# One token tile of six computed with the whole expert table in place of gathers, in turns of three groups

## The chip, the cores and the metric

The kernel runs on one core of one Trainium2 chip. The metric is the device time of one execution in microseconds (us), lower is better. All arithmetic is in fp32, except for the bf16 pieces of one bias row.

## The reference, cut to what matters

64 sequences of 85 tokens with 128 features pass five stages, each but the first added to the stream `h` after a layer norm: a token projection (A), a linear attention over X X^T (A), a product-key expert lookup (T and U, the part that is changed), a causal linear attention (L) and eight dense experts with routing (M).

The lookup scores each token against 2 x 128 keys per head and keeps the best 8 pairs of each of 8 heads. So 64 of 16,384 table rows belong to a token:

```python
w_down = w_down_embed[indices]            # indices = a * 128 + b, 64 a token
w_up = w_up_embed[indices]
x = jnp.einsum('nd,nhkd->nhk', q_tok, w_down)
x = jax.nn.gelu(x)
vals = x * jax.nn.softmax(best_s, axis=-1)
out = jnp.einsum('nhk,nhkd->nd', vals, w_up)
```

The dense experts compute `gelu(gelu(x @ w1[e] + b1[e]) @ w2[e] + b2[e])` for all 8 experts and sum them with gates.

## The kernel before, in words

Three sequences make a group (255 tokens, 21 groups; one sequence is left over and goes first). A group's tokens are packed into two tiles of 128 tokens, so there are 43 tiles. Each engine runs its own instruction list, written out by hand in `step`; semaphores alone tie the engines together. `run_steps` (L318) calls `step` once a group, and a step works on four groups at once: A and the scores of group s+1, the lookups of group s, L of group s-1, the experts of group s-2.

- GpSimd does nothing but gather (L448, L457): 64 indirect DMAs a tile, each fetching for every token one table row of 1 KB (the down half and the up half side by side). They land in `ring`, four units of 16 columns. A unit is gathered anew once TensorE has summed it (`u_sum`), and a tile's gathers start once its indices are there (`t_idx`).
- For each unit VectorE multiplies the down halves with the query and sums (`unit_dots`, L1207: two products of 1024 and two sums), ScalarE takes the gelu (`unit_gelu`) and scales the up halves (`unit_scale`, 16 instructions), TensorE adds them into `bank_u` with the identity (`unit_sum`, L528, four products of 512 columns).
- TensorE computes the scores (`t_scores`, L518), and everything of A, L and M. The dense experts (`experts`, L665) have 24 uses a group: expert e's hidden half 0, expert e-1's output, expert e's hidden half 1, and so on. The uses alternate between the banks `X[0]` and `X[1]`, so a use waits for ScalarE to have emptied the bank of the use before the last. All weights (`w1_s`, `w2_s`, 4 MB) stay in SBUF.
- VectorE finds the best keys (`t_best`, `t_pairs`, `t_decode`), normalises, masks and divides, and accumulates the experts' output.

One fp32 product stands in the trace as two matmul records and two weight loads, a transpose as one record.

## Time and profile before

| what | value |
|---|---|
| time, median of 3 runs | 3662.67 us (3661.31 to 3663.68) |
| the profiled execution: its own time, its span | 3662.9 us, 3661.1 us |
| TensorE (PE) busy | 2688.4 us, 73% |
| VectorE (DVE) busy | 2339.4 us, 64% |
| ScalarE (ACT) busy | 1982.6 us, 54% |
| GpSimd (POOL) busy | 2635.9 us, 72% |
| mean granted TensorE clock | 0.802 of 2.4 GHz |
| moved by DMA | 379.28 MB, mean 104 GB/s |

Busy time is the time in which an engine has an instruction in work; the waits and the issuing between instructions are not in it. A matmul record's span holds the array's latency too, so the distance between the starts of two records tells more than its length.

### The profile page before, as it was taken

The page shows a single profiled execution, that of the slowest core. Times are in us where ns is not written, and L with a number is a line of the kernel's source. Part 1 is how long each engine was busy: PE and PEld are TensorE (multiplying, and loading weights), DVE is VectorE, ACT ScalarE, POOL GpSimd, SP SyncE. Part 2 cuts the span into 40 slices and gives each one's busy share as a digit, 9 for nine tenths or more (in the row PEclk, how much of TensorE's full clock was granted, in tenths as well). Part 3 has the DMA queues.
Part 4 walks back from the last instruction along what each step waited for, and adds up shares of the span by engine and source line. Part 5 has one row for each costly group of instructions (what it writes and reads, how often), then busy time and mean ns, then how long its engine had stood idle before and what let it go on. Part 6 is the DMA issues. An engine that isn't in the chain of part 4 may idle for free.

```text
span 3661.1 us, 45179 instructions
## 1 busy us (share of the span) xinstructions
PE 2688.4 (73%) x10631; PEld 1685.2 (46%) x10631; DVE 2339.4 (64%) x8457; ACT 1982.6 (54%) x5053; POOL 2635.9 (72%) x2772
## 2 busy tenths in 40 slices
PE   4455768777787877777687777778777787877588
PEld 2132535454454545445454544545454454545366
DVE  4456666666767666676766666676656667676643
ACT  1334555555556555555656555565655555565554
POOL 3777777777777777777777777777777777777740
PEclk7567778877888887888888778888887788888788
DMA  3233333343333334343434344333433334343320
GB/s 98 82 106 109 107 108 107 110 112 107 110 105 110 106 109 110 107 110 106 109 106 110 106 111 110 106 109 106 110 108 110 110 107 110 106 110 106 107 64 3
DMA packets 155414, 379.28 MB, mean 104 GB/s; under 512 B 50602, under 2 KB 66860, under 8 KB 154924
## 3 DMA queue, kind: packets, MB, share of 16 engines
q0 software_dynamic: 135168, 358.12, 35.4%
q1 hardware_dynamic: 20012, 19.10, 1.7%
q14 instruction: 216, 1.77, 0.2%
q8 instruction: 18, 0.29, 0.0%
HBM read 368.62 MB, written 2.79 MB: 101 GB/s over the span
## 4 chain that ended last, share of the span: by engine, by line
POOL 65%; issue 23%; PE 8%; ACT 2%; DVE 1%; DMA 1%; POOLq 0%; SPq 0%; DVEq 0%; ACTq 0%
POOL ring L457 65%; PE bank_x L680 1%; PE bank_u L534 1%; PE bank_x L676 1%; PE bank_s L525 1%; PE bank_l L610 1%; PE bank_l L618 1%; PE bank_l L606 1%; ACT ring L861 1%; DMA ring<-in_table_dram,idx 0%; ACT ht L922 0%; PE bank_l L572 0%; PE bank_l L585 0%; DVE xu L1219 0%; ACT vx L810 0%
## 5 line engine op out<-in xcount | busy, mean ns | idle before, releaser
L457 POOL DMA_INDIRECT ring<-in_table_dram,idx x2752 | 2633.4, 957 | 892.5 <-issue 890.0
L861 ACT ACTIVATE ring<-ring,vu 128x128 f32<-128x128 f32 (+1 forms) x2752 | 820.8, 389 | 86.5 <-DVE vu L1230 86.5
L534 PE MATMUL bank_u<-ring,ident 128*128 128x512 f32 (+1 forms) x1376 | 745.0, 692 | 108.1 <-ACT ring L861 108.1
L1216 DVE TENSOR_TENSOR ring<-ring,bank_q 128x1024 f32<-128x1024 f32 (+1 forms) x344 | 404.1, 1216 | 568.7 <-DMA ring<-in_table_dram,idx 509.1
L676 PE MATMUL bank_x<-z3t,w_s 128*128 128x255 f32 (+1 forms) x1408 | 438.2, 446 | 207.1 <-ACT ht L922 207.1
L922 ACT ACTIVATE ht<-bank_x,b_s 128x255 f32<-128x255 f32 (+1 forms) x704 | 289.1, 463 | 420.6 <-PE bank_x L676 418.7
L534 PEld LDWEIGHTS bank_u<-ring,ident 128*128 128x128 f32 (+1 forms) x1376 | 305.5, 228 | 450.8 <-issue 321.1
L676 PEld LDWEIGHTS bank_x<-z3t,w_s 128*128 128x128 f32 x1408 | 294.6, 222 | 312.5 <-ACT ht L922 230.4
L1219 DVE TENSOR_REDUCE xu<-ring 128x8 f32<-128x1024 f32 (+1 forms) x344 | 402.1, 1210 | 0.0
L680 PE MATMUL bank_x<-ht,w_s 128*128 128x255 f32 (+1 forms) x1408 | 357.2, 399 | 21.9 <-ACT ht L922 21.9
L680 PEld LDWEIGHTS bank_x<-ht,w_s 128*128 128x128 f32 x1408 | 280.6, 205 | 77.3 <-ACT ht L922 36.7
L525 PE MATMUL bank_s<-ck,qt_s 128*128 128x512 f32 (+1 forms) x344 | 261.6, 853 | 13.0 <-ACT qt_s L810 13.0
L810 ACT ACTIVATE sc<-bank_s 128x512 f32<-128x512 f32 (+1 forms) x172 | 102.7, 597 | 241.9 <-PE bank_s L526 241.9
L855 ACT ACTIVATE th<-xu 128x16 f32<-128x16 f32 (+1 forms) x172 | 36.9, 215 | 318.0 <-DVE xu L1219 316.7
L572 PE MATMUL bank_l<-av_s,z2t 128*85 128x512 f32 x128 | 101.7, 921 | 137.4 <-ACT vx L810 136.0
L855 ACT ACT_TABLE_LOAD x125 | 160.4, 1283 | 52.0 <-issue 50.1
L927 ACT ACTIVATE eo<-bank_x,b_s 128x255 f32<-128x255 f32 (+1 forms) x176 | 82.3, 467 | 163.4 <-PE bank_x L680 163.4
L1145 DVE MAX8 s<-sc 128x8 f32<-128x128 f32 (+1 forms) x688 | 140.9, 276 | 5.8 <-ACT sc L810 5.4
L525 PEld LDWEIGHTS bank_s<-ck,qt_s 128*128 128x128 f32 (+1 forms) x344 | 91.2, 281 | 99.7 <-issue 60.3
L922 ACT ACT_TABLE_LOAD x103 | 132.1, 1283 | 1.8
L1376 DVE SCALAR_TENSOR_TENSOR acc<-eo,gb,acc 128x85 f32<-128x85 f32 x448 | 110.8, 300 | 27.4 <-ACT eo L927 24.7
L618 PEld LDWEIGHTS bank_l<-vx,sm 85*85 85x85 f32 x1024 | 112.2, 195 | 13.5 <-issue 10.3
(197 smaller groups left out, 3525.2 us busy)
## 6 DMA issues: line engine op xcount, KB each, us to landing
ring<-in_table_dram,idx POOLq DMA_INDIRECT x2752
w_s<-in_w_dram SPq DMA_DIRECT2D x2, 2048.0 KB
x_s<-in_xg_dram SPq DMA_DIRECT2D x21, 191.2 KB, 4.3
out_dram<-acc SPq DMA_DIRECT2D x21, 127.5 KB, 2.9
h1p<-h SPq DMA_DIRECT2D x43, 42.5 KB
h<-h2p SPq DMA_DIRECT2D x43, 42.5 KB
ring<-in_pq_w_dram SPq DMA_DIRECT2D x1, 512.0 KB, 3.7
ring<-in_pkeys_dram SPq DMA_DIRECT2D x1, 512.0 KB, 4.2
```

The lines of the kernel that those rows point to most:

```text
L457: pool.indirect_dma_start(ring[0:rows, u, k, :], None, table, bass.IndirectOffsetOnAxis(ap=idx[0:rows, j, c:c + 1], axis=0)).then_inc(gath ...
L525: mm(S[c % 2][0:rows, :], qt_s[:, 0:rows], ck[:, cols], start=True, stop=False)
L534: ins = mm(U[0:rows, :], ident[0:rows, 0:rows], ring[0:rows, u, 4 * c:4 * c + 4, D:ROW], start=(u == 0 and c == 0), stop=(u == UNITS - 1 a ...
L618: ins = mm(G[odd][0:N, m * (LD + 1):(m + 1) * (LD + 1)], sm[:, odd, m, :], vx[:, b, 2 * m + odd, :], start=True, stop=True)
L676: ins = mm(X[i % 2][:, m * n:m * n + n], w1_s[:, e, k * D:(k + 1) * D], x, start=True, stop=True)
L680: ins = mm(X[i % 2][:, 0:n], w2_s[:, e, m, :], ht[:, e % 2, m, 0:n], start=(m == 0), stop=(m == HB - 1))
L855: act.activation(th[0:rows, :], xu[0:rows, :], ACT.Gelu_apprx_tanh).then_inc(u_th, 1)
L861: ins = act.activation(up, up, ACT.Copy, scale=vu[0:rows, u, k:k + 1])
L922: ins = act.activation(ht[:, e % 2, k, 0:n], X[i % 2][:, m * n:m * n + n], ACT.Gelu, bias=b1_s[:, e, k:k + 1])
L1145: ch.did(dve.max(s8[r, i, :], sc[r, i, :]))
L1216: ch.did(tt(w, w, qrep[r, j, :].unsqueeze(1).to_broadcast([rows, half, D]), ALU.mult))
L1219: sums = dve.tensor_reduce(xu[r, i * half:i * half + half], ring[r, u, i * half:i * half + half, 0:D], AX.X, ALU.add)
```

## The change

- The 21 groups are taken in 7 turns of three: steps D, E and F. Each turn has six tiles. Five are gathered as before (one in D, two each in E and F). The first tile of D is computed **without gathers**, all along D, E and F of the turn, in two halves of 64 table columns b.
- For this tile and a half: `d_x` (L843) multiplies 64 blocks of 128 down rows, turned, with the tile's queries into `X[1]`, four blocks (a chunk) at a time; ScalarE takes the gelu of the chunk into `gs` (`d_gelu`, L1180). `d_w` (L860) builds the tile's weight of every table row: for each of 128 tokens one product of two one-hot matrices over the token's 64 picks, `hot1` (128 columns a) and `hot2` (64 columns b, times the share), which VectorE makes (`d_spots`, L1647) in 16 rounds of 8 tokens. VectorE multiplies each round into `gs` (`d_weigh`, L1662). `d_o` (L878) sums 64 blocks of `gs` times the up rows. `d_add` adds the result to the tile's residual.
- All of `d_x`, `d_w` and `d_o` goes through the one bank `X[1]`. The dense experts have `X[0]` alone, so each use waits for ScalarE to have emptied the use before it.
- The table is streamed from HBM in each turn, 32 chunks of down rows and 32 of up rows (256 KB each), four ahead. The down rows are turned once at the start (`table_turns`): 32 chunks are loaded, transposed by TensorE, copied by ScalarE and stored to HBM.
- The experts' weights no longer stay in SBUF: two experts' weights are held, and ScalarE's queue loads those of expert e+2 (two transfers of 256 KB) after expert e's output.
- `unit_dots` uses one fused multiply-and-sum of 128 elements for each of the unit's 16 columns, with an accumulator read after each. `unit_scale` stands between the experts' uses on ScalarE, four columns after each use.
- Several tiles share SBUF (`kv` and `gram`, `h1` and `h0`, `z3` and `z2`). After the last turn there are three steps without lookups (1 and 2 with L and experts, 3 with experts), where before there were two.

The core of the diff:

```diff
@@ experts on TensorE @@
-                    if not (first(g) and i < 2):
-                        pe.wait_ge(x_out, g * USES + (i - 1))
+                    if not (first(g) and i < 1):
+                        pe.wait_ge(x_out, g * USES + i)
...
-                            ins = mm(X[i % 2][:, m * n:m * n + n], w1_s[:, e, k * D:(k + 1) * D], x, start=True, stop=True)
+                            ins = mm(X[0][:, m * n:m * n + n], w1_b[:, e % 2, k * D:(k + 1) * D], x, start=True, stop=True)
@@ new on TensorE @@
+            def d_x(R, half, lo, hi):
+                for c in range(lo, hi):
...
+                        pe.wait_ge(d_act, R * 33 + half * 17 + c)
+                    pe.wait_ge(d_tab[c % 4], loads(R, half, c))
+                    for q in range(CH):
+                        ins = mm(X[1][:, q * 128:q * 128 + 128], tb[:, c % 4, q, :], qd[:], start=True, stop=True)
+                    ins.then_inc(d_used, 1)
+            def d_w(R, half, lo, hi):
+                for r in range(lo, hi):
+                    pe.wait_ge(d_hot, R * 32 + half * 16 + r + 1)
...
+                        pe.wait_ge(d_dve, R * 34 + half * 17 + r)
+                    o = X[1][:, :].rearrange("p (i n) -> p n i", n=ROUND)
+                    for p in range(ROUND // 2):
+                        ins = mm(o[:, 2 * p, :], hot1[0:64, r % 2, p, :], hot2[0:64, r % 2, p, :], start=True, stop=True)
+                    ins.then_inc(d_even, 1)
+                    pe.wait_ge(d_even, R * 32 + half * 16 + r + 1)
+                    for p in range(ROUND // 2):
+                        ins = mm(o[:, 2 * p + 1, :], hot1[64:128, r % 2, p, :], hot2[64:128, r % 2, p, :], start=True, stop=True)
+                    ins.then_inc(d_ps, 1)
+            def d_o(R, half, lo, hi):
...
+                        ins = mm(X[1][:, 0:D], gs[:, i, :], tb[:, c % 4, q, :], start=(i == 0), stop=(i == HALF - 1))
@@ new on VectorE @@
+            def d_spots(R, half, r):
...
+                tt(hot2[:, r % 2, :, :], iota[:, half * HALF:half * HALF + HALF].unsqueeze(1).to_broadcast(shape2),
+                   cols[:, 1, m].unsqueeze(2).to_broadcast(shape2), ALU.is_equal).then_inc(d_eq, 1)
+                tt(hot1[:, r % 2, :, :], iota.unsqueeze(1).to_broadcast(shape1),
+                   cols[:, 0, m].unsqueeze(2).to_broadcast(shape1), ALU.is_equal)
...
+                tt(hot2[:, r % 2, :, :], hot2[:, r % 2, :, :],
+                   cols[:, 2, m].unsqueeze(2).to_broadcast(shape2), ALU.mult).then_inc(d_hot, 1)
+            def d_weigh(R, half, r):
...
+                g = gs[:, :, r * ROUND:r * ROUND + ROUND]
+                tt(g, g, X[1][:, :].rearrange("p (i n) -> p i n", n=ROUND), ALU.mult).then_inc(d_dve, 1)
@@ unit_dots @@
-                half = UR // 2
-                for i in range(2):
-                    w = ring[r, u, i * half:i * half + half, 0:D]
-                    ch.did(tt(w, w, qrep[r, j, :].unsqueeze(1).to_broadcast([rows, half, D]), ALU.mult))
...
+                for k in range(UR):
+                    w = ring[r, u, k, 0:D]
+                    ins = dve.tensor_tensor_reduce(w, w, qrep[r, b, :], 1.0, 0.0, ALU.mult, ALU.add, xu[r, k:k + 1])
@@ the gathers @@
-            with pool.Fori(1, GROUPS + 1) as g:
-                gather(g * 2 - 1, 0, 128, False)
-                gather(g * 2, 1, 128, False)
+            with pool.Fori(0, TURNS) as R:
+                gather(R * 5 + 1, R * 6 + 1, 2, 128, False)
+                gather(R * 5 + 2, R * 6 + 3, 0, 128, False)
+                gather(R * 5 + 3, R * 6 + 4, 1, 128, False)
+                gather(R * 5 + 4, R * 6 + 5, 0, 128, False)
+                gather(R * 5 + 5, R * 6 + 6, 1, 128, False)
```

TensorE's list at one block of experts, before (bank_x0 and bank_x1 are the two banks; w1_s and w2_s the weights; "waits" names the semaphores):

```order
L676 MATMUL bank_x0<-z3t,w1_s 128x85 [waits x_out]
L676 MATMUL bank_x0<-z3t,w1_s 128x85
L680 MATMUL bank_x1<-ht,w2_s 128x85 [waits x_out]
L680 MATMUL bank_x1<-ht,w2_s 128x85 x3
L676 MATMUL bank_x0<-z3t,w1_s 128x85 [waits x_out]
```

And the same block in the changed kernel's step:

```order
L813 MATMUL bank_x0<-z3t,w1_b 128x255 [waits w_in1,x_out]
L813 MATMUL bank_x0<-z3t,w1_b 128x255
L816 MATMUL bank_x0<-ht,w2_b 128x255 [waits x_out]
L816 MATMUL bank_x0<-ht,w2_b 128x255 x3
L813 MATMUL bank_x0<-z3t,w1_b 128x255 [waits x_out]
```

The output product has moved from the second bank into the first, so each `x_out` is now that of the use just before it.

TensorE's list in step E behind the first scores of L. Before, the turning of the queries (L516) and the weighted sums (L618) came next. Now three rounds of `d_w` stand around them:

```order
L745 MATMUL bank_l1<-qt,kt 85x85 x3
L871 MATMUL bank_x1<-hot2,hot1 128x64 [waits d_dve,d_hot]
L871 MATMUL bank_x1<-hot2,hot1 128x64 x3
L875 MATMUL bank_x1<-hot2,hot1 128x64 [waits d_even]
L875 MATMUL bank_x1<-hot2,hot1 128x64 x3
L871 MATMUL bank_x1<-hot2,hot1 128x64 [waits d_dve,d_hot]
L871 MATMUL bank_x1<-hot2,hot1 128x64 x3
L875 MATMUL bank_x1<-hot2,hot1 128x64 [waits d_even]
L875 MATMUL bank_x1<-hot2,hot1 128x64 x3
L651 MATMUL bank_s0<-ident,q_s 128x128 [waits t_q]
```

Every round waits for VectorE's product of the round before (`d_dve`) and for its one-hot matrices (`d_hot`), and half-way for its own first four products.

VectorE's list in step E behind the norms; before, the experts' accumulation (here L1807) came there at once:

```order
L1666 TENSOR_TENSOR gs<-gs,bank_x1 128x64x8 [waits d_ps]
L1654 TENSOR_TENSOR hot2<-bank_q,cols 128x256
L1656 TENSOR_TENSOR hot1<-bank_q,cols 128x512
L1659 TENSOR_TENSOR hot2<-hot2,cols 128x256 [waits d_eq]
L1807 SCALAR_TENSOR_TENSOR acc<-eo,gb,acc 128x85 [waits m_acc,x_out] x2
L1666 TENSOR_TENSOR gs<-gs,bank_x1 128x64x8 [waits d_ps]
L1654 TENSOR_TENSOR hot2<-bank_q,cols 128x256
L1656 TENSOR_TENSOR hot1<-bank_q,cols 128x512
L1659 TENSOR_TENSOR hot2<-hot2,cols 128x256 [waits d_eq]
```

Four instructions a round are new, 16 rounds in E and 16 in F, and the first of each four waits for TensorE.

## Rows read from the trace of the kernel before

**Rows 1.** The page, part 4: the chain that ended last

```profile
POOL 65%; issue 23%; PE 8%; ACT 2%; DVE 1%; DMA 1%; POOLq 0%; SPq 0%; DVEq 0%; ACTq 0%
```

**Rows 2.** The page, part 5: busy us, mean ns, idle before, releaser

```profile
L457 POOL DMA_INDIRECT ring<-in_table_dram,idx x2752 | 2633.4, 957 | 892.5 <-issue 890.0
...
L1216 DVE TENSOR_TENSOR ring<-ring,bank_q 128x1024 f32<-128x1024 f32 (+1 forms) x344 | 404.1, 1216 | 568.7 <-DMA ring<-in_table_dram,idx 509.1
...
L1219 DVE TENSOR_REDUCE xu<-ring 128x8 f32<-128x1024 f32 (+1 forms) x344 | 402.1, 1210 | 0.0
```

**Rows 3.** Timeline of POOL: start, length; first gather and those of tiles 1, 42

```profile
57.81 1.30 POOL L457 DMA_INDIRECT ring<-in_table_dram,idx  x1 [54.42 <-issue]
...
148.18 0.96 POOL L457 DMA_INDIRECT ring<-in_table_dram,idx  x1 [0.30 <-issue]
...
3449.60 0.94 POOL L457 DMA_INDIRECT ring<-in_table_dram,idx  x1 [0.30 <-issue]
```

**Rows 4.** Windows: span, busy PE, PEld, DVE, ACT, POOL (x count), clock, DMA share, GB/s

```profile
3551.00:3627.00 76.00, 62.76 (x343) 48.95 (x343) 31.27 (x122) 30.47 (x64) 0.00 (x0) 0.87 0.01 3
```

**Rows 5.** Timeline of PE, the last steps: gates spread, last expert

```profile
3550.89 0.40 PE L663 MATMUL bank_l<-gd,ones 3*128 3x24 f32 x2
...
3626.72 0.40 PE L663 MATMUL bank_l<-gd,ones 3*128 3x24 f32 x2 [0.48 <-DVE gd L1357]
...
3652.81 1.02 PE L676 MATMUL bank_x<-z3t,w_s 128*128 128x255 f32 x4
3654.85 1.97 PE L680 MATMUL bank_x<-ht,w_s 128*128 128x255 f32 x8 [1.02 <-ACT ht L922]
```

**Rows 6.** Timeline of ACT, the same place

```profile
3656.86 0.47 ACT L927 ACTIVATE eo<-bank_x,b_s 128x255 f32<-128x255 f32 x1 [2.15 <-PE bank_x L680]
```

**Rows 7.** Timeline of PE, scores and tokens

```profile
1799.89 1.02 PE L525 MATMUL bank_s<-ck,qt_s 128*128 128x512 f32 x2
...
1802.04 1.02 PE L676 MATMUL bank_x<-z3t,w_s 128*128 128x255 f32 x4
1802.90 1.89 PE L680 MATMUL bank_x<-ht,w_s 128*128 128x255 f32 x8
...
1815.05 0.39 PE L478 MATMUL bank_s<-tok_ws,x_s 96*85 96x128 f32 x2
...
1817.90 1.13 PE L676 MATMUL bank_x<-z3t,w_s 128*128 128x255 f32 x4
```

**Rows 8.** Timeline of PE, the small products of A

```profile
1843.08 0.83 PE L487 MATMUL bank_s<-z 85*128 85x128 f32 x6
1843.75 0.73 PE L489 MATMUL bank_s<-mean_col,z 85*128 85x1 f32 x6
...
1844.59 3.64 PE L534 MATMUL bank_u<-ring,ident 128*128 128x512 f32 x8
1848.06 0.83 PE L497 MATMUL bank_s<-wv_s,gram 128*128 128x128 f32 x6
...
1854.33 2.07 PE L563 MATMUL bank_l<-z2t,ak_s 128*128 128x255 f32 x4
```

**Rows 9.** Groups by form: VectorE at 256 and 512, ScalarE at 512, a weight load

```profile
L676 PEld LDWEIGHTS bank_x<-z3t,w_s 128*128 128x128 f32 x1408 | 294.6, 222 | 312.5 <-ACT ht L922 230.4 <-issue 43.0
...
L810 ACT ACTIVATE sc<-bank_s 128x512 f32<-128x512 f32 x168 | 100.3, 597 | 236.8 <-PE bank_s L526 236.8
...
L1283 DVE TENSOR_TENSOR qe<-bank_l,dn 85x256 f32<-85x256 f32 x128 | 48.0, 415 | 2.2
...
L1254 DVE TENSOR_TENSOR qe<-bank_l,mx 85x512 f32<-85x512 f32 x64 | 43.9, 686 | 2.2
```

**Rows 10.** Timeline of DVE: two lookups of 128 elements, a value load between

```profile
1888.21 0.28 DVE L1150 FIND_INDEX8 i<-s,sc 128x8 uint32<-128x128 f32 x1
...
1888.47 0.28 DVE L1150 FIND_INDEX8 i<-s,sc 128x8 uint32<-128x128 f32 x1
```

**Rows 11.** The page, part 6: the issue of a 512 KB load, us to landing

```profile
ring<-in_pkeys_dram SPq DMA_DIRECT2D x1, 512.0 KB, 4.2
```

More of the change, by code:

```diff
@@ new lines, in second, with following, chunk, loads @@
+        def second(R, k):
+            s = order(R, k)
+            return None if k not in "DEF" else (2 * s, 0 if k == "D" else 1, 1)
+        def following(R, k, more):
+            s = order(R, k)
+            if not more or k not in "RDEF":
+                return None
+            return (2 * s + 1, s + 1, 1, 2) if k in "RF" else (2 * s + 1, s + 1, 0, 0)
+        def chunk(R, half, c):
+            return R * (4 * NCH) + half * 2 * NCH + c
+        def loads(R, half, c):
+            return (R * NCH + (half * NCH // 2 + c // 4 + 1)) * 16
@@ new lines, in step @@
+                if k == "F":
+                    sp.wait_ge(t_h2, R * 5 + 4)
+                    unpack(h2, h2p[:, 1, :], 1, unpacked[1])
+                if k in "DEF" and more:
+                    pack(s + 1, NB)
+                if k in "EF":
+                    feed(R, 0 if k == "E" else 1, not more)
+                if k == "1":
+                    sp.wait_ge(t_h2, R * 5 + 1)
+                    unpack(h2, h2p[:, 1, :], 1, unpacked[1])
+                    sp.wait_ge(d_dve, R * 34)
+                    unpack(h2d, hres[:, 3, :], 0, unpacked_d)
@@ L446, in _, with gather @@
             pool.memset(halves[LD:D, 1:2], 1.0).then_inc(consts, 1)
[L448 to L449 removed]
+            def gather(t, turn, j, rows, first):
+                pool.wait_ge(t_idx, turn + 1)
                 for u in range(UNITS):
@@ L796, in step @@
-                if cur:
-                    unit_sum(t0 + 1, 2, rows)
-                if att:
-                    route(s - 1, att)
-                    experts(s - 1, att, 0, 1)
-                if cur:
-                    unit_sum(t0 + 1, 3, rows)
-            run_steps(pe, step)
+                    l_keys(*att, 0)
+                if late:
+                    a_gram_of(s + 1, NB)
+                if tail:
+                    d_x(R, 0, 0, 1)
+                sums(3)
+                if lead:
+                    d_w(R, w, 4, 5)
@@ new lines, in step @@
+                if att:
+                    l_weighted(att[0], 0)
+                if late:
+                    t_scores(late[0], 128)
+                if tail:
+                    d_x(R, 0, 4, 5)
+                if att and att[1] == NB:
+                    l_scores(*att, 1)
+                sums(4)
+                if att and att[1] == NB:
+                    l_weighted(att[0], 1)
+                    l_scores(*att, 2)
+                ex(5, 6)
+                if att and att[1] == NB:
+                    l_weighted(att[0], 2)
@@ new lines, in step @@
+                sums(6)
+                if tail:
+                    d_x(R, 0, 7, 8)
+                if lead:
+                    d_o(R, w, 9, 12)
+                if att:
+                    l_turn_out(*att, h2d if k in "D1" and not first(R) else h2)
+                if lead:
+                    d_o(R, w, 12, 16)
+                sums(7)
+                if tail:
+                    d_x(R, 0, 8, 9)
+                if k == "E":
+                    d_x(R, 1, 0, 3)
+                if att:
+                    route(*att)
+                    experts(*att, 0, 1)
@@ L807, in _ @@
+                if tail:
+                    d_x(R, 0, 9, 10)
+                if k == "E":
+                    d_x(R, 1, 3, 4)
+                sums(8)
+                if k == "E":
+                    d_x(R, 1, 4, 6)
+            all_steps(pe, step)
         @block.scalar
@@ new lines, in step @@
+                if moe:
+                    experts(moe[0], moe[2], 6, 7)
+                if att:
+                    l_out(*att)
+                if late:
+                    if k == "D" and not first(R):
+                        act.wait_ge(t_h2, R * 5)
+                    if k == "E":
+                        act.wait_ge(t_h2, R * 5 + 3)
+                    if k == "F":
+                        act.wait_ge(t_h2, R * 5 + 2)
+                    t_keep(late[2], 2 if k == "F" or k == "R" else 0, 128)
@@ new lines, in step @@
+                hot(5)
+                if att:
+                    l_queries(*att, lc, (2,))
+                weigh(4)
+                hot(6)
+                share(4)
+                for r in range(5, 13):
+                    weigh(r)
+                    hot(r + 2)
+                dots(5)
+                if late:
+                    a_add(s + 1, NB)
+                weigh(13)
+                hot(15)
+                ex(4, 5)
+                share(5)
+                weigh(14)
+                if late:
+                    tc = t_normalise(late[0], late[1], late[2], 128)
@@ new lines, in step @@
+                weigh(15)
+                if att:
+                    l_bounds(*att, lc)
+                    l_mask(att[0], 0)
+                    l_divide(att[0], 0, lc)
+                dots(6, late[0] if late else None)
+                if att and att[1] == NB:
+                    l_mask(att[0], 1)
+                if late:
+                    t_best(late[0], 128, tc, 0, 2)
+                if att and att[1] == NB:
+                    l_divide(att[0], 1, lc)
+                share(6)
```

1077 lines of the change are left out of this document (673 added, 404 removed).

## The prediction

> **What bounds the kernel now.** I read the chain of waits first, the group of the gathers second, the timeline of GpSimd third. The chain lies on the gathers for 65% of the span and on issuing for 23% [rows 1]: GpSimd fetches, waits for nothing but its own issuing (890 of its 892.5 us of idle time), and fetches again [rows 2]. Tile 1 begins at 148.18, tile 42 at 3449.60 [rows 3], so a tile takes 3301.4 / 41 = 80.5 us, and six take 483. Then I asked what stands ready to bound a kernel with fewer gathers. VectorE waits 568.7 us before its dots, nearly all for gathers [rows 2]. TensorE's share of 73% tells little, since the span of a record holds latency. Its price is the distance between starts: 0.112 us for a record of 128 columns behind 128 columns of weights (six in 0.67), 0.43 us for one of 512 columns (eight in 3.47) [rows 8], 0.215 for one of 255 (four in 0.86) [rows 7]. Best of all there is one step in which no gather, lookup, token product or score runs, only L and the experts: it takes 3626.72 - 3550.89 = 75.8 us on TensorE [rows 5], which is busy for 62.8 of 76 at a clock of 0.87 [rows 4]. All sums are against the profiled span of 3661.1; its own time is 3662.9, and the median 3662.67, so 2 us are added at the end.
>
> **What goes.** One tile of six: 80.5 us of GpSimd in each of 7 turns, 564 us in all. If nothing else bound the kernel, a turn would take 5 x 80.5 = 403 us.
>
> **What TensorE gets, in a turn (three steps).**
> - What it had: three times 75.8 = 227. Scores: a chunk is (1802.04 - 1799.89) / 2 = 1.08, so four chunks of two tiles take 8.6 a step; tokens 2.85 [rows 7]; the small products of A 1.5 and 6.3 [rows 8]: 19.2 a step, 58 a turn. Unit sums of five tiles: 20 x 3.47 = 69. Together 354.
> - Dense products: 128 matmuls of `d_x` and 128 of `d_o` are 256 records each, at 0.112 [rows 8]: 29 and 29. `d_w` has 256 matmuls, 512 records of 64 columns behind weights 128 wide. No row has this shape. The nearest are the same weights with 128 columns (0.112) and with 1 column, six of which lie inside 0.84 us with three transposes behind them (under 0.14) [rows 8]: the weights set the pace, and I take 0.112, 57. Together 115.
> - Waits inside the dense work. Half-way through each of 32 rounds TensorE waits for its own four products, about 0.24 us (a row of eight records is 1.97 long where 1.73 is their pace [rows 5, 7]): 8. Ten rounds follow directly on the round before and so wait for VectorE's product, 0.69 [rows 9] and two hand-overs, 1.1 each: 11. Seven chunks of `d_x` follow directly on one before and wait for ScalarE's gelu of 512 columns (nearest row 0.60 [rows 9]), 1.1 each: 8. Together 27.
> - The single bank of the experts. A hidden half whose successor waits for ScalarE costs 3654.85 - 3652.81 = 2.04 instead of 0.86, so 1.18 more; an output 3656.86 + 0.47 - 3654.85 = 2.48 instead of 1.73, so 0.75 more [rows 5 to 7]. A step has seven blocks of hidden, output, hidden (1.93 each) and two uses more: 15.9, so 48 a turn. That ScalarE scales four columns between the uses is hidden by the output product (1.73).
> - What cancels: `d_x` is put where TensorE waits at a step's start. The gather-free step idles 13.2 us [rows 4]; I let dense work and unit sums fill half, 20 a turn.
>
> Sum: 354 + 115 + 27 + 48 - 20 = **524 us** a turn. That is more than the 403 of the gathers and more than the 483 of today. Its ends: everything filled and no wait inside the dense work gives 477; nothing filled, and weights that come late (below), 580.
>
> On the pace of `d_w` and `d_x` a rule speaks against the change. The rows show six different weight sets of 128 columns in 0.67 us, where one load is 0.22 long [rows 8, 9], so loads run beside the products although all use the whole array. The Trainium skill, page "TensorE: Matmul & The Clock Gate", Part 3, says that a weight load overlaps with matmuls in flight only where its row group differs, and `d_w`'s four products all sit in the same half of the rows. By the rule a record would cost 0.22 + 0.11 = 0.33. By this, the trace does not agree, and the sum stays with 0.112.
>
> **VectorE.** A round adds products of 256, 512, 256 and 512 elements: 0.415 + 0.686 + 0.415 + 0.686 = 2.2 [rows 9], so 35 in E and 35 in F. The old unit costs 2 x 1.216 + 2 x 1.210 = 4.85 [rows 2]. The fused dot with its accumulator read is not in the trace; the nearest row is another pair of instructions over 128 elements, 0.26 from pair to pair [rows 10], so 16 make 4.2; with a base as long as the 256-element product (0.415) they would make 6.6. I take no change: -13 to +35 us a turn on an engine that is not the end. That part of the change may not do what it says.
>
> **ScalarE** loses 64 scalings a turn and gains 32 gelus; it has the most room, and is hidden but for the waits above. **SP** waits inside `feed` for all of `d_o`, with a tile's unpacking and the store of the experts queued behind; both are needed a step later.
>
> **Start and end.** The table pass is 64 transfers of 256 KB. At 512 KB in 4.2 us [rows 11] one after the other they take 134; several in flight I put at 84, in part beside the first tile's gathers, which end at 148. The tokens of group 1 are packed only behind it, so tile 1's gathers begin at about 165 instead of 148 (148 to 215). The first turn has neither L nor experts in full and goes by the gathers: 415. After the last gather came 132 us. Now there is one more step of L and experts: 35 for the rest of F, twice 75.8 + 15.9 + 6 = 98, and a last step with experts alone. There an expert waits for the load that was issued after the output but one: 4.2 + 2.04 + 2.48 = 8.7 instead of 3.8, with seven of them and the gates 65. Together 296.
>
> **Total:** 165 + 415 + 6 x 524 - 19 (the last turn has no tokens to prepare) + 296 = 4001, and 2 outside the span: **4003 us**, 9% slower. The turn at which the change would break even is (3661 - 165 - 415 + 19 - 296) / 6 = 467 us. About 0.2% (7 us) is what a measurement of this kernel can tell from no change.
>
> **Rivals.**
> - *The gathers still end it* (faster). GpSimd stays busy at 80.5 a tile because TensorE's waits take in the dense work: 165 + 403 + 6 x 403 + 296 = 3282. It decides this way while TensorE's turn is under 403. For it: the interleaving, and that TensorE is idle for a quarter of the span. Against it: pure pace is already 354 - 40 + 115 = 429. Chance 0.09.
> - *VectorE ends it.* A step is 161 now, less 568.7 / 21 = 27 of waiting for gathers [rows 2], 134. D has one tile less, 114; E and F have 35 more, 169: 452, if all of TensorE's waits are filled. That gives 3570; with a us of waiting in each of 32 rounds 3765. Chance 0.12, half of it below the old time.
> - *The streamed weights come late in every step* (slower still). Loads of e+2 go out after output e and are needed two uses later, in D to F too, beside gathers and table chunks on the same queues: 2.5 us for each of 24 experts more, 585 a turn, 4370. For it: 4.2 us to land [rows 11]; against it: mostly more work stands between. Chance 0.07.
> - *Weight loads don't overlap in `d_x`, `d_w`, `d_o`*: 1024 records at 0.33 give 223 us more a turn, 5340. This is the rule above. Chance 0.01.
> - *The forecast*, TensorE as the end, 3730 to 4340: 0.71.
>
> **The numbers.** The range 3600 to 4360 holds the forecast's own and most of VectorE's case, and leaves out the gathers' and the slowest cases, under 0.2. Faster: 0.09 + 0.06 = 0.15. Within 0.2%: 0.02. Slower: 0.83.
>
> **What would show it.** Right: in the chain, GpSimd falls from 65% to under a quarter and TensorE leads; GpSimd has idle time before a unit's first gather, ended by the unit sum; a turn takes about 524; records of `d_x` and `d_w` lie 0.11 apart at a full clock; nearly every use of the experts' bank is preceded by a wait for ScalarE; the stretch behind the last gather is near 300. Wrong: gathers 1.25 us apart without gaps (first rival); VectorE over 90% busy in E and F (second); waits of the experts' products that end with a DMA (third); starts 0.3 apart (fourth).

## The result, and the profile after

| | before | after |
|---|---|---|
| median of ten runs | 3661.5 us | 5310.9 us |
| ratio, 95% interval | | 1.450 (1.447 to 1.454) |
| profiled execution: own time, span | 3662.9, 3661.1 us | 5288.8, 5287.1 us |
| mean granted clock of TensorE | | 0.755 |
| a turn of three steps | 483 us | 703 us |

The change makes the kernel 45% slower. The direction was forecast, the size was not: 4003 us, and a range from 3600 to 4360.

The page of the kernel after, parts 1, 2 (the row of the clock) and 4 (the beginning of the row by engine):

```profile
PE 4145.6 (78%) x17787; PEld 2827.8 (53%) x17787; DVE 2479.9 (47%) x13238; ACT 2064.9 (39%) x4886; POOL 2206.0 (42%) x2323
...
PEclk7677677777778685887877877867878587787777
...
PE 10%; ACT 2%; DVE 1%; DMA 1%; issue 1%; ACTq 0%; DVEq 0%
```

GpSimd, at 65% of the chain before [rows 1], is gone from it, and TensorE leads. But the chain covers only some 15% of the span: it was followed back from the end and broke off. It can't say what paced the turns, so I went by the groups and the waits. Part 5 of the page (some lines of it):

```profile
L589 POOL DMA_INDIRECT ring<-in_table_dram,idx x2304 | 2203.7, 956 | 2731.9 <-PE bank_u L669 1225.4
...
L813 PE MATMUL bank_x<-z3t,w_b 128*128 128x255 f32 (+1 forms) x1408 | 476.8, 471 | 178.3 <-ACT eo L1257 96.7
L816 PE MATMUL bank_x<-ht,w_b 128*128 128x255 f32 (+1 forms) x1408 | 447.8, 474 | 209.6 <-ACT ht L1252 209.6
...
L1666 DVE TENSOR_TENSOR gs<-gs,bank_x 128x512 f32<-128x512 f32 x224 | 153.9, 687 | 904.4 <-PE bank_x L875 904.4
...
L871 PE MATMUL bank_x<-hot 64*128 64x64 f32 x1792 | 380.1, 379 | 71.4 <-DVE gs L1666 70.5
```

GpSimd's gathers are as long as before, 956 ns against 957 [rows 2], but it now stands idle for 2731.9 us, and the largest part, 1225.4, is ended by a unit sum of TensorE: a place in the ring comes free late. Most of the rest is for indices that come late: in the fifth turn 118.5 us, 98.2 of them in one wait, against 183.9 for unit sums. VectorE waits 904.4 us for the weight products and TensorE 70.5 for VectorE's answer to them, so in the weight rounds TensorE is the slow side. The uses of the experts' one bank wait for ScalarE, 96.7 and 209.6 us.

The timeline of POOL, the first gather of tile 1, of the second, fifth and sixth turn, and the last gather:

```profile
162.05 0.96 POOL L589 DMA_INDIRECT ring<-in_table_dram,idx  x1 [11.94 <-DVE idx L1601]
...
717.31 0.95 POOL L589 DMA_INDIRECT ring<-in_table_dram,idx  x1 [0.30 <-issue]
...
2840.03 0.94 POOL L589 DMA_INDIRECT ring<-in_table_dram,idx  x1 [2.23 <-DVE idx L1601]
...
3543.21 0.94 POOL L589 DMA_INDIRECT ring<-in_table_dram,idx  x1 [2.38 <-DVE idx L1601]
...
4938.00 0.95 POOL L589 DMA_INDIRECT ring<-in_table_dram,idx  x1 [0.30 <-issue]
```

So the forecast's sum can be laid beside the measured one. Start 162 (165 forecast). First turn 717.3 - 162.1 = 555 (415). The next six (4938.0 - 717.3) / 6 = 703 each (524 less the 19 once). End 5287.1 - 4938.0 = 349 (296). The surplus of 1286 us over the 4001 of the span is 140 in the first turn, 1096 in the six, 53 at the end and -3 at the start. Windows of the first turn, of the fifth, of its steps D, E and F, and of 29 us within E (columns as in [rows 4]):

```profile
162.10:717.30 555.20, 436.18 (x1778) 297.81 (x1779) 287.22 (x1631) 203.26 (x542) 304.25 (x320) 0.69 0.39 111
2840.00:3543.20 703.20, 559.15 (x2474) 382.23 (x2474) 344.78 (x1844) 288.30 (x676) 304.72 (x320) 0.77 0.36 105
2895.20:3075.80 180.60, 130.81 (x540) 81.13 (x539) 87.90 (x514) 88.41 (x192) 62.60 (x67) 0.79 0.31 90
3075.80:3338.70 262.90, 217.14 (x984) 153.15 (x983) 130.20 (x680) 99.35 (x238) 127.21 (x135) 0.77 0.39 112
3338.70:3598.40 259.70, 211.02 (x955) 147.91 (x954) 126.58 (x649) 100.52 (x246) 114.94 (x121) 0.77 0.38 109
3173.00:3202.00 29.00, 25.53 (x102) 22.60 (x102) 9.81 (x21) 1.88 (x2) 6.82 (x8) 0.50 0.13 39
```

The last row holds the surprise. TensorE is busy for 25.5 of 29 us, and its granted clock is 0.50 throughout, 1.2 GHz. The stretch holds weight rounds and, between them, four records of another product. The timeline of PE there, and before it a round at full clock:

```profile
3159.92 1.10 PE L871 MATMUL bank_x<-hot 64*128 64x64 f32 x8
3161.08 1.10 PE L875 MATMUL bank_x<-hot 64*128 64x64 f32 x8
...
3177.74 1.97 PE L871 MATMUL bank_x<-hot 64*128 64x64 f32 x8 [0.78 <-DVE gs L1666]
3179.76 1.96 PE L875 MATMUL bank_x<-hot 64*128 64x64 f32 x8
3182.50 1.97 PE L871 MATMUL bank_x<-hot 64*128 64x64 f32 x8 [0.78 <-DVE gs L1666]
3184.53 1.96 PE L875 MATMUL bank_x<-hot 64*128 64x64 f32 x8
3186.42 2.07 PE L698 MATMUL bank_l<-z2t,ak_s 128*128 128x255 f32 x4
```

A round with other work behind it costs 3162.11 - 3159.92 = 2.2 us in the one place (the next product starts at 3162.11) and 3186.42 - 3182.50 = 3.9 in the other. A round with another round right behind it waits 0.78 us for VectorE besides: 3182.50 - 3177.74 = 4.8. From the starts of all records and the clock at them: within a line, records of the rounds come 0.112 us apart at full clock and 0.213 at half, and only 926 of 3091 such pairs (30%) fell at full. Of the dots with every row (L857) it was 1162 of 1559 (75%), of the sum over the table (L887) 98%. Adding up, record by record, how long each kind of work holds TensorE in the fifth turn, and the idle time before it: rounds 103.7 and 10.6 us, dots 39.9 and 14.5, table sum 30.3 and 2.9, experts 122.7 and 52.3, unit sums 75.1 and 5.8, scores 48.8 and 4.1, the rest 138.6 and 53.8. The clock was at half for 317 of 703 us, against 181 of 484 in a stretch of three steps before the change.

### The profile page after: what moved, and what is told of

The parts are those of the page before. It is cut to its first block and busy times, and to the rows that moved or that the text cites. A ratio compares the mean times of both kernels' runs of the same rounds, so it can differ in the third digit from the quotient of the medians.

```text
span 5287.1 us, 64993 instructions
## 1 busy us (share of the span) xinstructions
PE 4145.6 (78%) x17787; PEld 2827.8 (53%) x17787; DVE 2479.9 (47%) x13238; ACT 2064.9 (39%) x4886; POOL 2206.0 (42%) x2323
## 5 line engine op out<-in xcount | busy, mean ns | idle before, releaser
L589 POOL DMA_INDIRECT ring<-in_table_dram,idx x2304 | 2203.7, 956 | 2731.9 <-PE bank_u L669 1225.4
L813 PE MATMUL bank_x<-z3t,w_b 128*128 128x255 f32 (+1 forms) x1408 | 476.8, 471 | 178.3 <-ACT eo L1257 96.7
L816 PE MATMUL bank_x<-ht,w_b 128*128 128x255 f32 (+1 forms) x1408 | 447.8, 474 | 209.6 <-ACT ht L1252 209.6
L1666 DVE TENSOR_TENSOR gs<-gs,bank_x 128x512 f32<-128x512 f32 x224 | 153.9, 687 | 904.4 <-PE bank_x L875 904.4
L1627 DVE CUSTOM_DVE_ANT_0 ring<-ring,bank_q 128x128 f32<-128x128 f32 (+1 forms) x2304 | 492.1, 282 | 58.5 <-ACT bank_q L1103 34.6
L816 PEld LDWEIGHTS bank_x<-ht,w_b 128*128 128x128 f32 x1408 | 315.1, 239 | 338.1 <-ACT ht L1252 289.6
L813 PEld LDWEIGHTS bank_x<-z3t,w_b 128*128 128x128 f32 x1408 | 291.6, 230 | 333.5 <-ACT eo L1257 170.4
L871 PE MATMUL bank_x<-hot 64*128 64x64 f32 x1792 | 380.1, 379 | 71.4 <-DVE gs L1666 70.5
L871 PEld LDWEIGHTS bank_x<-hot 64*128 64x128 f32 x1792 | 342.6, 283 | 165.3 <-issue 104.4
L875 PE MATMUL bank_x<-hot 64*128 64x64 f32 x1792 | 384.1, 382 | 12.9
L857 PE MATMUL bank_x<-qd,tb 128*128 128x128 f32 x1792 | 303.8, 322 | 104.6 <-ACT gs L1185 104.5
L875 PEld LDWEIGHTS bank_x<-hot 64*128 64x128 f32 x1792 | 345.0, 284 | 51.4 <-PE bank_x L871 51.4
L857 PEld LDWEIGHTS bank_x<-qd,tb 128*128 128x128 f32 x1792 | 269.1, 226 | 154.5 <-ACT gs L1185 103.4
L887 PE MATMUL bank_x<-tb,gs 128*128 128x128 f32 x1792 | 226.6, 281 | 18.4 <-DMA tb<-in_table_dram 18.4
L887 PEld LDWEIGHTS bank_x<-tb,gs 128*128 128x128 f32 x1792 | 216.1, 195 | 33.6 <-DMA tb<-in_table_dram 21.9
```

Of the source, the lines that this page charges most:

```text
L589: pool.indirect_dma_start(ring[0:rows, u, k, :], None, table, bass.IndirectOffsetOnAxis(ap=idx[0:rows, j, c:c + 1], axis=0)).then_inc(gath ...
L813: ins = mm(X[0][:, m * n:m * n + n], w1_b[:, e % 2, k * D:(k + 1) * D], x, start=True, stop=True)
L816: ins = mm(X[0][:, 0:n], w2_b[:, e % 2, m, :], ht[:, (2 * e + m // 2) % 3, m % 2, 0:n], start=(m == 0), stop=(m == HB - 1))
L857: ins = mm(X[1][:, q * 128:q * 128 + 128], tb[:, c % 4, q, :], qd[:], start=True, stop=True)
L871: ins = mm(o[:, 2 * p, :], hot1[0:64, r % 2, p, :], hot2[0:64, r % 2, p, :], start=True, stop=True)
L875: ins = mm(o[:, 2 * p + 1, :], hot1[64:128, r % 2, p, :], hot2[64:128, r % 2, p, :], start=True, stop=True)
```

## The experiments

Times are medians of two runs (of three in 3), which lie up to 33 us apart in one kernel. The experiments ran on four chips, on which the kernel before took 3659 to 3666 us, so a difference between two of them is good to some 20 us (an estimate from these). The windows show one turn each; the later turns of one kernel differ among themselves by up to 31 us (649 to 679 in the kernel of 11).

**1. Without the weight rounds.** The bodies of `d_w`, `d_spots` and `d_weigh` are emptied, and the waits on them counted down:

```
 def d_w(R, half, lo, hi):
-    for r in range(lo, hi):
-    ...
+    pass
```

> The changed kernel without its weight rounds: the products of the one-hot rows and the comparisons that make those rows are left out, so the dense token tiles come out wrong; the dots with every row, the sum over the table, the streamed weights and the single expert bank all stay. In the turn from 2895.2 to 3598.4 us of the changed kernel TensorE was occupied 103.7 us by these rounds and idle 10.6 us in them. Theory A (the rounds run at half clock and keep the clock down around them): a turn falls by more than what they hold, 150 to 200 us of 703, the record spacing of the scores and of the experts moves towards full clock, and the kernel takes 4110 to 4410 us. Theory A' (the rounds cost what they hold, nothing around them): 114 us a turn, 4620 us. Theory B (the idle time behind the single expert bank is what costs): the rounds filled waits, so a turn falls by under 60 us, and the time stays over 4950 us.

Measured 4323.7 us. Window of a turn:

```profile
2291.70:2861.50 569.80, 443.04 (x1964) 281.23 (x1963) 283.89 (x1724) 288.34 (x676) 303.83 (x320) 0.83 0.45 129
```

A turn falls from 703.2 to 569.8: the rounds are worth 133 us, of which they hold TensorE for 104 and idle 11. The other 19 lie elsewhere: all other products together hold TensorE for 455.5 us with the rounds and 443.0 without them, and the idle time outside the rounds is 133 and 127 us. The time at half clock falls from 317 to 191 us, that at full clock only from 386 to 379: nearly all that the rounds add is time at half clock. The kernel's time is that of theory A, but the turn fell by 133 us, 140 on the mean of six turns, between A' (114) and A (150 to 200): most of the price is in the rounds themselves, little of it around them.

**2. Without the dense tile.** `d_x`, `d_w`, `d_o` and what serves them are emptied; the table pass stays.

> The changed kernel without its dense tile: dots with every row, weight rounds, sum over the table and the stream of the table's chunks are left out, so one token tile of six comes out wrong; the pass that turns the table, the five gathered tiles a turn, the fused dots, the streamed weights and the single expert bank stay. This prices the rest of the change. Theory A: with 174 us of occupancy and 28 us of idle time gone from a turn and the clock released, a turn is bounded by five tiles of gathers, 5 x 73 = 365 to 400 us, and the kernel takes 3200 to 3450 us. Theory A' (only what the dense products hold goes): 703 - 202 = 501 us a turn, 4090 us. Theory B (the single bank and the streamed weights are what costs): over 4300 us. Theory C (streamed weights come late): the waits for them stay at over 15 us a turn.

Measured 3917.5 us, 7% slower than before although a sixth of the gathers is gone and nothing dense is done. A turn is 502 us (e.g. 2083.9 to 2586.0), the 501 of theory A': only what the dense products hold and idle goes. The kernel's 4090 of that theory was too high mostly because it left out the first turn, which falls too, from 555 to 438 us. So the dense products are not the whole of it, and the base of my sum was in question.

**3. The same with two banks for the experts.** Uses alternate between the banks, as before the change:

```
-                            ins = mm(X[0][:, m * n:m * n + n], w1_b[:, e % 2, ...
+                            ins = mm(X[i % 2][:, m * n:m * n + n], w1_b[:, e % 2, ...
```

> As the kernel without the dense tile, with the experts on two banks again, as before the change (the second bank is free without the dense products); it leaves the dense tile out too. The difference from that kernel is the price of the single bank. My prediction had it at 15.9 us a step, 48 us a turn: if TensorE ends a turn in both, this kernel is 250 to 330 us shorter. If the gathers end a turn of the kernel without the dense tile, both take the same within 40 us, and the price shows in TensorE's idle time only. Theory B wants over 300 us.

Measured 3632.9 us, 285 less, inside the first outcome's 250 to 330, though the gathers end two of the three steps. In a turn the experts held TensorE for 122.4 us with 50.9 idle before; now 106.6 with 19.3: together 47.4, where the forecast had 48. Some of it is hidden in the turns (464 against 502), since the gathers now end steps E and F; the rest shows in the last steps, where from the end of the gathers on 344 us become 260. The clock has a part in that: in the first two steps that only have L and experts it was at half for 44 of 104 and 93 of 121 us with one bank, for 34 of 90 and 24 of 85 with two. The waits of GpSimd in a turn of this kernel, us in total, times, longest:

```profile
POOL ring L585 <- issue: 97.5, 320, 0.3
POOL ring L585 <- DVE idx L1541: 61.5, 1, 61.5
```

Even here GpSimd waits once a turn, for 61.5 us. In step D the dense tile is scored in the place of one whose gathers would run meanwhile; the next gathered tile's indices come only after the step's whole front end. D has one tile of gathers and takes 142.6 us.

**4 and 5. Streamed weights and the scores' bias, undone on top of 3.** First all experts' weights resident, then also the bias rows on 128 partitions:

```
-                            pe.wait_ge(w_in[e % 2], (g * (E // 2) + (e // 2 + 1)) * 32)
+                            pe.wait_ge(w_in[e % 2], E // 2 * 32)
```

```
-        cb3 = below[:, 0:HEADS * EXP].bitcast(BF16)
-        ones3 = below[:, 1280:1280 + 64].bitcast(BF16)
+        cb3 = sb("cb3", [D, 2 * HEADS * EXP], BF16)
+        ones3 = sb("ones3", [128, 128], BF16)
```

> As the kernel without the dense tile and with two banks for the experts (3633 us; one token tile of six left out), with all experts' weights resident again instead of streamed. In it the gathers end steps E and F (160 us each for two tiles of 80.4) and step D takes 142.6 us of which GpSimd waits 61.5. TensorE waited 106.6 us for streamed weights in the whole kernel. Theory C (the waits for the weights lie on the path wherever the gathers do not end the step): they are 5 to 8 us of step D and of each step at the end, so 6 x 6.5 + 3 x 6.5 = 59 us less, 3550 to 3600 us. If other waits take their place: 3620 to 3645 us.

> The same with the scores' bias rows in a tile of 128 partitions again as well; the dense tile is left out. All that is left of the change are five gathered tiles a turn of three steps, the fused dots and the fixed order. Step D scores two tiles: 24 records of scores held 17.6 us where before they would hold 12.9, so 5 us less in each of six D steps: 30 us below the kernel with resident weights, 3515 to 3575 us. A turn then takes 2 x 160.8 + about 131 = 453 us, against the 354 us for everything but the dense products and the bank that my sum had.

Measured 3546.1 and 3508.1 us: 87 and 38 less, each a few us below the range that was expected. Of the 87, 46 us lie behind the last gather (260 become 214). Of the 38, the two profiles show only 22. A turn is then 452 us. With five tiles of 80.5 = 403 of gathers, it is still 49 over them.

**6. Half of the gathers on top of 5.** The loop over a unit's columns goes in twos after the first tile:

```
-                    for k in range(UR):
+                    for k in range(0, UR, 1 if first else 2):
```

> As the kernel without the dense tile, with two expert banks, resident weights and the bias rows on 128 partitions (3508 us, a turn 452 us, of which the gathers' pace sets steps E and F), but only every other gather is made, so that GpSimd needs 40 us for a tile instead of 80; the rows not fetched are stale, the sums wrong. This measures the term of my sum that the gathers have hidden: three steps of everything but the dense products, which I put at 354 us. If the term was right: a turn of 345 to 375 us, 2900 to 3050 us. If the steps' own waits hold TensorE (step D took 131 us with one tile's sums, where my sum had about 109): E and F then take 131 + 14 = 145 each, a turn 420 us, 3290 to 3380 us.

Measured 3331.4 us. A turn begins at 1985.3 and ends at 2422.6:

```profile
1985.30:2422.60 437.30, 350.22 (x1433) 220.52 (x1438) 282.14 (x1713) 252.72 (x631) 152.46 (x160) 0.84 0.21 53
```

437 us with the gathers out of the way, where my sum had 354. This is the second outcome that was named, and the largest single error of the forecast: 83 us a turn. (The mean of six turns is 428.) Record by record, the unit sums hold TensorE 85.4 us and idle 18.7 before them, for ScalarE's scaled rows (forecast: 69 in all); the scores take 42.5 (26); all else, experts, L, tokens and A, 290.7 (259). In all TensorE is busy for 350.2 us and idle for 87.1, and the clock is at half for 143 us.

**7. The bias rows alone.** The edit of 5 in the kernel of 1.

> As the kernel without the weight rounds (4324 us; dense tiles wrong), with the three rows of the scores' bias back in a tile of 128 partitions whose other rows are zero, as before the change, instead of three rows on partitions 96 to 98. Theory D (a product on three rows lets neither its own nor the next weights load beside a running product): a chunk of scores took 1.372 us at full clock in the kernel without the dense tile, 1.074 before; with 24 chunks a turn that is 7 us at full and about 12 at half clock, so 4240 to 4285 us, and the two records of a chunk 0.430 apart instead of 0.533. If the place of the rows makes no difference: 4310 to 4340 us and 0.533.

Measured 4258.3 us, 65 less and inside theory D's range, so 11 a turn (also by the means of six turns, 564 and 553 us). The two runs of the kernel of 1 lie 29 us apart. Timeline of PE, scores at full clock, rows on partitions 96 to 98 (kernel of 1):

```profile
1591.45 1.13 PE L660 MATMUL bank_s<-ck,qt_s 128*128 128x512 f32 x2
1592.51 0.39 PE L661 MATMUL bank_s<-qe_all 3*128 3x512 bf16 x1
1592.83 1.12 PE L660 MATMUL bank_s<-ck,qt_s 128*128 128x512 f32 x2
```

and on 128 partitions (this kernel):

```profile
1563.10 1.02 PE L660 MATMUL bank_s<-ck,qt_s 128*128 128x512 f32 x2
1563.96 0.38 PE L661 MATMUL bank_s<-cb,ones 128*128 128x512 bf16 x1
1564.17 1.02 PE L660 MATMUL bank_s<-ck,qt_s 128*128 128x512 f32 x2
```

A chunk takes 1.38 us against 1.07, and its first two records lie 1.06 / 2 = 0.53 apart against 0.86 / 2 = 0.43. The columns are the same; the product on three rows makes the chunk 0.3 us longer, as theory D had it. That weight loads are the reason is not shown.

**8. Weight products on all 128 rows.**

```
-  mm(o[:, 2 * p, :], hot1[0:64, r % 2, p, :], hot2[0:64, r % 2, p, :], ...
+  mm(o[:, 2 * p, :], hot1[:, r % 2, p, :], hot2[:, r % 2, p, :], ...
```

> The changed kernel with one edit: each weight product contracts all 128 partitions of the one-hot rows instead of 64, so that two tokens' weights are added together and the dense tiles come out wrong; the count and the order of all instructions stay. Theory D (half of the array's rows idle is why the clock stays at half in the rounds although TensorE is busy): the rounds' records go from 0.213 to 0.112 us apart, a turn falls by 40 to 80 us, and the kernel takes 4830 to 5070 us. If the clock goes by something else (narrow products, whatever their rows), nothing changes: 5280 to 5340 us.

Measured 5179.3 us, between both outcomes. 38% of the records' pairs fell at full clock instead of 30%. Full rows alone don't do it.

**9. The same without the wait between the halves of a round** (`pe.wait_ge(d_even, ...)` goes).

> As the kernel whose weight products contract all 128 rows (5179 us; two tokens' weights added, so the dense tiles come out wrong), and without the wait between the two halves of a round, which full rows have no need of. Theory W (the waits inside a round leave TensorE just enough idle time to keep the clock at half in the rounds): with one of two waits gone the rounds run more often at full clock, 20 to 50 us a turn less, 4880 to 5060 us. Theory N (the clock goes by what the products are, not by these waits): only the wait's own time goes, 16 + 16 rounds x about 0.15 us = 5 us a turn, 5140 to 5180 us.

Measured 5102.4 us: 77 less, between both outcomes again. The share at full clock stayed (39%), which speaks for the wait's own time, 77 / 224 rounds = 0.34 us each where I had written 0.24 in the prediction and 0.15 in the expectation. The two kernels ran on different chips, whose kernels before differ by 7 us.

**10. Wider products, 64 rows.** The wide factor on both sides, 128 moving columns:

```
-  mm(o[:, 2 * p, :], hot1[0:64, r % 2, p, :], hot2[0:64, r % 2, p, :], ...
+  mm(X[1][:, p * 128:p * 128 + 128], hot1[0:64, r % 2, p, :], hot1[0:64, r % 2, p, :], ...
```

> The changed kernel with the same number of weight products, still of 64 rows, but each with 128 moving columns instead of 64 (the wider of the two factors on both sides, two tokens in one place, so the dense tiles come out wrong). The dots with every row are products of 128 columns too, came 0.112 us apart at full clock like the weight products, and were three quarters of the time at full clock. Theory N (narrow products do not bring the clock up, though TensorE is busy with them back to back): the rounds now run mostly at full clock although they do twice the work, 0.112 us apart, and a turn falls by 30 to 70 us: 4890 to 5130 us. Otherwise (the clock goes by something else in this stretch, as the waits for VectorE) the spacing stays and the kernel takes 5280 to 5420 us.

Measured 5250.7 us, between both outcomes, with 38% at full clock. Twice the columns cost nothing, and wider products on 64 rows don't bring the clock either.

**11. Both: 128 rows and 128 columns.**

> The changed kernel with weight products of the very shape of the dots with every row: 128 rows and 128 moving columns (the wider factor on both sides, two tokens added, so the dense tiles come out wrong), the count, order and waits as in the change. Theory S (the shape of the products keeps the clock at half in the rounds): their records then come 0.112 us apart mostly, as the dots' did, and the kernel takes 4830 to 5060 us. Theory P (the place does: the rounds stand in a stretch with short waits for VectorE in every round, whatever the products): over half of the records stay 0.213 apart and the kernel takes 5130 to 5230 us, as with full rows alone.

Measured 4981.7 us; 2645 of 3113 pairs (85%) at full clock. The same place in the program as shown above, two neighbouring rounds, and the window around it:

```profile
2966.06 1.16 PE L871 MATMUL bank_x<-hot 128*128 128x128 f32 x8 [0.78 <-DVE gs L1666]
2967.28 1.16 PE L875 MATMUL bank_x<-hot 128*128 128x128 f32 x8
2969.22 1.16 PE L871 MATMUL bank_x<-hot 128*128 128x128 f32 x8 [0.78 <-DVE gs L1666]
...
2940.00:2980.00 40.00, 31.72 (x193) 23.22 (x192) 21.44 (x70) 10.19 (x17) 17.81 (x19) 0.98 0.26 68
```

The rounds come 3.2 us apart instead of 4.8, with four times the work in each product and the very same wait of 0.78 us for VectorE. So neither the place nor the waits hold the clock down, but what the products are (theory S). With products of 64 rows and 64 columns this stretch ran at 1.2 GHz although TensorE was busy for 25.5 of 29 us. Experiments 10 and 11 differ in the rows alone (38% and 85%). Experiments 8 and 11 differ in more than the width: the wide products of 10 and 11 also write to neighbouring columns of the bank, where the others write to every eighth, and multiply with other values. What of this counts was not told apart.

The rounds held TensorE for 79.8 us of a turn here and left it idle for 11.3, 91 in all, against 114 in the change: of the 38 us that the rounds cost over the forecast's 76, 23 went away with the clock.

**12. One-hot factors in bf16.**

```
-        hot1 = sb("hot1", [128, 2, ROUND // 2, EXP])
+        hot1 = sb("hot1", [128, 2, ROUND // 2, EXP], BF16)
```

> The changed kernel with the two one-hot factors of the weight rounds held in bf16 (the shares of the dense tile are rounded to bf16 there), all else the same. A product in f32 is two records of TensorE, in bf16 one, so that the rounds have 256 records a turn instead of 512. Theory A (the rounds' cost is their records at half clock): the 103.7 us that they hold in a turn become 40 to 55, and a turn falls by 50 to 70 us: 4890 to 5010 us. If the clock comes back to full in the rounds as well, a turn falls by 80 to 110 us: 4650 to 4830 us. If the rounds wait for VectorE's comparisons anyway, the turn falls by under 25 us: over 5160 us.

Measured 4744.8 us, the best of the kernels that keep every part, still 30% over the kernel before. The time is that of the last-but-one outcome, its reason only half right: 43% of the pairs were at full clock. A turn is 628 us, 75 less than in the change, so the dense tile costs 126 a turn instead of 201. The rounds hold TensorE 30.1 us a turn instead of 103.7, because a product is one record instead of two and a record is shorter too, 0.106 us at half clock and 0.056 at full.

## Why the prediction was wrong

A turn of 703 against 524, term by term. A term's time is what its records hold TensorE for, with the idle time before them:

| term, us a turn | forecast | measured | from |
|---|---|---|---|
| everything but the below | 354 | 437 | 6 |
| single bank of the experts | 48 | 47 | 3 against 2 |
| dots and table sum, with their waits | 66 | 88 | records of the fifth turn |
| weight rounds, with their waits | 76 | 114 | records of the fifth turn |
| bias rows on three partitions | not in it | 11 | 7 |
| waits that the dense work fills | -20 | -1 | below |
| sum | 524 | 696 | |

What is left to 703 is in part the streamed weights (4.2 us of waits in the turn shown) and is not split further. The terms come from single turns of different kernels, so each can be off by some us.

- **The mechanism held.** TensorE took over from the gathers; GpSimd idles and is released by unit sums; the experts' bank is followed by waits for ScalarE. The bank, priced from a hand-over seen in the trace, came out within 1 us.
- **"What it had, 354" was the first step that failed.** Its prices were distances at full clock (3.47 us for a unit sum, 8.6 for the scores of a step), and its gather-free step ran at a clock of 0.87 with 13.2 us of idle time [rows 4]. A stretch with scores, sums and tokens has 0.84 and waits more (experiment 6): 87 us of idle time a turn, where three gather-free steps have 40. Of the 87, 19 are waits for ScalarE before the unit sums. Before the change only 8 us of idle time stood before the sums of six tiles, so the change's own order of the scalings may have a part in them; no run tests it. The trace of before had the better number. Its window over a stretch of three steps with scores and sums of six tiles:

```profile
1758.50:2242.10 483.60, 370.42 (x1467) 233.53 (x1465) 322.62 (x1170) 276.53 (x701) 366.63 (x384) 0.81 0.40 108
```

  TensorE is busy 370 of 484 us there at a clock of 0.81. Less the sums of a sixth tile, a sixth of the 96 us that sums held it there, that is 354 of busy time alone: the forecast's whole term, with no idle time in it. Experiment 6 measured 350 busy and 87 idle. I had dismissed the busy share as latency.
- **"No row has this shape; I take 0.112" was the second.** The pace was right at full clock and nearly double, 0.213, in 70% of the rounds: 114 us a turn where 76 stood. The range's bound for unseen costs took in a slower weight load, never a slower clock. The cost of a round at full clock was sized nearly right: 2.2 us alone and 3.2 with the next behind it (experiment 11, of another shape), where the sum had 2.0 and 3.1.
- **Dots and table sum** took 88 where 66 stood, 17 of it waits where 8 stood; a quarter of the dots' records fell at half clock too.
- **"Half of the idle time gets filled, 20 a turn" was the third.** The dense work holds TensorE and idles for 202 us in a turn, and the turn grew by 201 (703 against 502). In two steps: dots and table sum take 88 and made the turn only 68 longer (experiments 1 and 2): the idle time outside them fell by 9 us, and the other work held TensorE for 11 us less. The rounds take 114 and made it 133 longer, so they took as much back. Idle time was 144 us in a turn with all of the dense work, 127 without the rounds, 119 without any.
- **Left out:** the bias rows. The diff moves them under another tile on three partitions; I gave that no price, and it has one.
- **First turn 415.** It was priced by the gathers, but a full set of rounds and dots runs in it at a clock of 0.69; 555, and 441 without the rounds (experiment 1). **End 296** took 349: the rest of step F 56 where 35 stood, two steps of L and experts 108 and 107 where 98 stood, the last step 77 where 65 stood. In the two middle ones the clock was at half for 56 us each; the step that they were priced from had 20.5.
- **Rivals.** *The gathers still end it*: not with the dense work; without it they do in E and F, but D keeps a turn at 452. *VectorE ends it*: it is busy 345 of 703 us. *Streamed weights*: 87 us of the kernel, not 24 waits of 2.5 in each step. *Loads don't overlap*: records at 0.112 refute it here, at full clock and in 64 rows of the array too. By the rule of the Trainium skill, page "TensorE: Matmul & The Clock Gate", Part 3, as the prediction read it, they would be 0.33 apart; the trace doesn't agree. The same part also names a background weight buffer as a way for a load to run ahead, which the prediction left out.
- **The fused dots** did more than "no change":

```profile
3081.43 0.29 DVE L1627 CUSTOM_DVE_ANT_0 ring<-ring,bank_q 128x128 f32<-128x128 f32 x1 [1.26 <-ACT bank_q L1103]
3081.64 0.08 DVE L1627 DVE_READ_ACCUMULATOR2_ANT xu<- 128x1 f32 x1
3081.64 0.28 DVE L1627 CUSTOM_DVE_ANT_0 ring<-ring,bank_q 128x128 f32<-128x128 f32 x1
```

A dot and its read come 0.21 us after the one before, so a unit of sixteen takes 3.4 us where it took 4.85, and the lower end of my bounds (4.2) was too high. No run prices this part alone; VectorE is busy 64% of the time before and 47% after.

Could the idea pay? Not by undoing what was measured. With no dense work at all, two banks, resident weights and the old bias, the kernel took 3508 us, 153 under the kernel before. So the dense tile would have to cost under 153 / 7 = 22 us a turn (an estimate); it costs 201, and 126 with bf16 factors.

## What to carry to other kernels

Price a product at both clocks, and read from a stretch like the one to come how much of it ran at which; a price at full clock is a lower bound. When work moves from an engine that sets the pace to one that is 73% busy, the idle time there is mostly waiting for partners. New work fills some of it and brings waits of its own: here one part got 20 us back and another lost as much. Buffers given up for space (one bank for two, streamed for resident, three partitions for 128) have a price each, 285, 87 and 38 us when undone in this order in the kernel without the dense tile: together 409 of the 564 us that seven tiles of gathers less gave GpSimd back. Their prices beside the dense tile were measured for the bias rows alone (65 us, without the rounds).

## What the runs showed of the hardware

- Through 29 us of rounds of 64 rows and 64 columns (3173 to 3202) the granted clock stayed at 0.5 with 3.5 us idle. It stayed there until 3247.3, with other products among the rounds. The same records with 128 rows and 128 columns ran at full clock in the same place with the same waits. 128 of either alone changed little (38% of the records at full clock instead of 30%). What the chip weighs in this was not tried further.
- Four times the work in a product cost less time than the small one: 3.2 us a round against 4.8.
- A bf16 product on three rows between f32 products on 128 made a chunk of three records 0.3 us longer than one on 128 rows: 1.38 against 1.07 us.
- A fused multiply with sum over 128 columns, with the read of its accumulator, has a pace of 0.21 us on VectorE.
